# Spectral mixing with two ky a matmul in two column halves, and weights loaded a whole corner at a time

## The diff under test

The mixing takes two neighbouring ky in one matmul: 64 stationary columns (2 ky x 32 modes) against 128 moving columns (64 outputs x 2 ky). Two such matmuls go to the two column halves of the array, so 8 matmuls a slot replace 16, and one bank holds a slot. Half of each product (a ky with the other ky's weights) isn't used. Of the four 32-partition quarters of a bank ScalarE copies two and VectorE two, 256 elements each, into the place of that slot's own spectrum, in an order of ky that `idft_w` follows. Weights of a corner come in pieces of 16 outputs, with 16 KB runs, all of corner 1 in stage A and all of corner 2 after it. Eight slots are stored at a time, in 8 transfers with 512 B runs. The ring of tiles of the last stage is laid out anew, and the fetched modes are read with ky outside and output inside.

```diff
-WX = 8
-W_CHUNKS = 2 * MX // WX
-W_PLACE = (0, 1, 2, 0)
-MX_STORE = 4
+PIECE = 16
+PIECES = C // PIECE
+QUARTER = 4
+STORE_SLOTS = 8
...
+        head = sb("head", [P, 4 * NX, TILE])
+        xs = [head[:, i, :] for i in range(NX)]
+        sums = (head[:, NX:2 * NX, :].rearrange("p t n -> p (t n)")
+                .rearrange("p (k w c) -> p k w c", k=QD, w=WB))
+        mixed = spec[:].rearrange("p k y m -> p k (y m)")[:, :, 0:C * QUARTER]
+        weights = [head[:, t:t + 2 * NX, :].rearrange("p t n -> p (t n)").rearrange("p (o k) -> p o k", o=C)
+                   for t in (2 * NX, 0)]
...
-        raw = both[:, HC * RI * MY:].rearrange("p (r o k) -> p r o k", r=RI, o=HC)
+        raw_in_order = both[:, HC * RI * MY:].rearrange("p (r n) -> p r n", r=RI)
+        raw = raw_in_order.rearrange("p r (k o) -> p r o k", o=HC)
...
+        def quarter(slot, q):
+            lanes = slice(q * MODE, (q + 1) * MODE)
+            dst = mixed[lanes, slot].rearrange("p (j y o) -> p y j o", j=JJ, y=QUARTER)
+            src = m_bank[slot % 4][lanes].rearrange("p (y j o k) -> p y j o k", y=QUARTER, j=JJ, k=2)
+            return dst, src[:, :, :, :, q % 2]
...
-                sp.dma_start(wts[place][half * C:(half + 1) * C],
-                             w[:, :, xx:xx + WX, :].rearrange("i o x y -> i o (x y)")
-                             ).then_inc(w_in[place], 16)
+            def load_weights(i, piece):
+                for half, w in enumerate(((w1_re, w1_im), (w2_re, w2_im))[i]):
+                    o = slice(piece * PIECE, (piece + 1) * PIECE)
+                    sp.dma_start(weights[i][half * C:(half + 1) * C, o].rearrange("p o k -> p (o k)"),
+                                 w[:, o].rearrange("i o x y -> i (o x y)")).then_inc(w_in[i], 16)
...
+            sp.wait_ge(a_modes, B)
+            for piece in range(PIECES):
+                load_weights(1, piece)
+            def keep_mixed(first):
+                slots = slice(first, first + STORE_SLOTS)
+                sp.wait_ge(m_even, 2 * slots.stop)
+                sp.wait_ge(m_odd, 2 * slots.stop)
+                for q in range(QUAD):
+                    n = QUARTER * HC
+                    for jj in range(JJ):
+                        sp.dma_start(scratch[:, slots, jj, q * n:(q + 1) * n],
+                                     mixed[q * MODE:(q + 1) * MODE, slots, jj * n:(jj + 1) * n]).then_inc(m_out, 16)
+            for first in range(0, SLOTS, STORE_SLOTS):
+                keep_mixed(first)
+                if first + STORE_SLOTS == MX:
+                    for t in range(NX):
+                        load(0, t)
...
-                        for y in range(8):
-                            ky = 8 * half + y
-                            mm = pe.matmul(m_bank[g % 4][:, y * C:(y + 1) * C],
-                                           spec[:, slot, ky, :], wts[W_PLACE[j]][:, :, xx * MY + ky],
-                                           start=True, stop=True)
-                        mm.then_inc(m_mixed, 1)
+            for slot in range(SLOTS):
+                i, xx = (0, slot) if slot < MX else (1, SLOTS - 1 - slot)
+                if xx == (0, MX - 1)[i]:
+                    pe.wait_ge(w_in[i], 16 * 2 * PIECES)
+                if slot >= 4:
+                    pe.wait_ge(m_even, 2 * (slot - 3))
+                    pe.wait_ge(m_odd, 2 * (slot - 3))
+                for y in range(QUARTER):
+                    for j in range(2):
+                        ky = 2 * (QUARTER * j + y)
+                        k = xx * MY + ky
+                        mm = pe.matmul(m_bank[slot % 4][64 * j:64 * (j + 1), y * P:(y + 1) * P],
+                                       spec[:, slot, ky:ky + 2, :].rearrange("p y m -> p (y m)"),
+                                       weights[i][:, :, k:k + 2], start=True, stop=True)
+                mm.then_inc(m_mixed, 1)
...
-                act.wait_ge(m_mixed, g + 1)
-                if g % 8 == 0 and g >= 16:
-                    act.wait_ge(m_out[g // 8 % 2], 16 * (g // 16))
-                keep(g, nc.scalar.copy, m_even)
+            for slot in range(SLOTS):
+                act.wait_ge(m_mixed, slot + 1)
+                for q in (0, 2):
+                    dst, src = quarter(slot, q)
+                    nc.scalar.copy(dst, src).then_inc(m_even, 1)
```

More of the change, by code:

```diff
@@ L51 @@
 A_TILES = C // CH
-WX = 8
-W_CHUNKS = 2 * MX // WX
-W_PLACE = (0, 1, 2, 0)
-W_MODES = WX * MY // 8
-MX_STORE = 4
-STORES = 2 * MX // MX_STORE
+PIECE = 16
+PIECES = C // PIECE
+QUARTER = 4
+STORE_SLOTS = 8
 TILES = HH * W // TILE
@@ L120, in constants @@
     c["idft_h"] = np.tile(np.concatenate([np.cos(angle), -np.sin(angle)]), (JJ, 1))
-    angle = 2 * np.pi * (np.arange(MY)[:, None] * np.arange(W)[None, :] % W) / W
-    twice = np.where(np.arange(MY) > 0, 2.0, 1.0)[:, None] / (H * W)
+    order = np.arange(MY).reshape(2, QUARTER, 2).swapaxes(1, 2).ravel()
+    angle = 2 * np.pi * (order[:, None] * np.arange(W)[None, :] % W) / W
+    twice = np.where(order > 0, 2.0, 1.0)[:, None] / (H * W)
     e = np.concatenate([twice * np.cos(angle), -twice * np.sin(angle)]).astype(np.float32)
@@ L152, in sem @@
             return ctx.enter_context(nc.semaphore(name))
-        x_tiles = sb("x_tiles", [P, NX, TILE])
-        xs = [x_tiles[:, i, :] for i in range(NX)]
+        head = sb("head", [P, 4 * NX, TILE])
+        xs = [head[:, i, :] for i in range(NX)]
         idft_h = sb("idft_h", [P, 256])
@@ L167, in fno_layer @@
         dft_w = sb("dft_w", [P, WB, 64], stack=early)
-        sums = sb("sums", [P, QD, WB, SET], stack=early)
+        sums = (head[:, NX:2 * NX, :].rearrange("p t n -> p (t n)")
+                .rearrange("p (k w c) -> p k w c", k=QD, w=WB))
         cols = sb("cols", [P, KH, RI * MY], stack=early)
         spec = sb("spec", [P, SLOTS, MY, MODE], stack=early)
[L171 to L176, removed]
+        mixed = spec[:].rearrange("p k y m -> p k (y m)")[:, :, 0:C * QUARTER]
+        weights = [head[:, t:t + 2 * NX, :].rearrange("p t n -> p (t n)").rearrange("p (o k) -> p o k", o=C)
+                   for t in (2 * NX, 0)]
+        once = head[:, 2 * NX, :]
         dup = once[:, 0:P]
@@ L185, in fno_layer @@
         early.close()
-        home = sb("home", [P, TILES, TILE])
-        ring = xs + [home[:, t, :] for t in range(TILES)]
+        tail = sb("tail", [P, NX, TILE])
+        ring = [head[:, t, :] for t in (*range(2 * NX, 4 * NX), *range(2 * NX))] + [tail[:, t, :] for t in range(NX)]
         rows = [sb(f"row_modes{i}", [P, SL_ROWS, P], F32R) for i in range(2)]
@@ L197, in fno_layer @@
         var_eps, rstd, scale, shift = (small[:, i:i + 1] for i in range(4, 8))
-        scratch = nc.dram_tensor("mixed_modes", [RI * B, SLOTS, C * MY], F32).ap()
+        scratch = nc.dram_tensor("mixed_modes", [RI * B, SLOTS, JJ, HC * MY], F32).ap()
         ps_main = psum("ps_main", [P, 4, BANK])
@@ L214, in fno_layer @@
         ring_in = [sem(f"ring_in{i}") for i in range(RING)]
-        w_in = [sem(f"w_in{i}") for i in range(3)]
+        w_in = [sem(f"w_in{i}") for i in range(2)]
         a_sums = sem("a_sums")
@@ L224, in fno_layer @@
         m_odd = sem("m_odd")
-        m_out = [sem(f"m_out{i}") for i in range(2)]
+        m_out = sem("m_out")
         raw_in = sem("raw_in")
@@ L265, in fno_layer @@
         n_const = 12
-        m_bank = [ps_slice[0:MODE, 0, :], ps_slice[0:MODE, 1, :], ps_main[0:MODE, 3, :], ps_main[0:MODE, 2, :]]
+        m_bank = [ps_slice[:, 0, :], ps_slice[:, 1, :], ps_main[:, 3, :], ps_main[:, 2, :]]
+        def quarter(slot, q):
[3 more added lines that the diff above has]
+            return dst, src[:, :, :, :, q % 2]
         block = ctx.enter_context(nc.Block())
@@ L312, in load_image @@
                     load_tile(b, t)
-            between = [None, (0, 0), (0, 1), (2, 0), (2, 1)]
-            for i, chunk_half in enumerate(between):
-                if chunk_half == (2, 0):
+            for i in range(PIECES + 1):
+                if i == 1:
                     sp.wait_ge(setup_done, 5)
-                if chunk_half:
-                    weights(*chunk_half)
+                if i:
+                    load_weights(0, i - 1)
                 else:
                     load_image(0, NX)
-                with sp.Fori(max(B * i // len(between), 1), B * (i + 1) // len(between)) as b:
+                with sp.Fori(max(B * i // (PIECES + 1), 1), B * (i + 1) // (PIECES + 1)) as b:
                     load_image(b, 0)
@@ L334, in _ @@
             sp.wait_ge(a_sums, B * A_TILES)
[L335 to L350, removed]
+            sp.wait_ge(a_modes, B)
[15 more added lines that the diff above has]
+                        load(0, t)
             def fetch_modes(b):
-                src = scratch.rearrange("(r b) k n -> r b k n", r=2)
+                src = scratch.rearrange("(r b) k j n -> r b k j n", r=2)
                 for first in range(2):
@@ L357, in fetch_modes @@
                         for r in range(2):
```

(9 more changed lines are left out.)

## The computation

```python
x_ft = rfft2(x)                                                     # 16 x 16 modes are kept in each of two corners
top = einsum('bixy,ioxy->boxy', x_ft[:, :, :MX, :MY], w1)           # MX = MY = 16, complex, w1, w2: 64 x 64 x 16 x 16
bot = einsum('bixy,ioxy->boxy', x_ft[:, :, H - MX:, :MY], w2)
x_spec = irfft2(top and bot put in their corners, zero elsewhere)
h = gelu(x_spec + einsum('oi,bixy->boxy', conv_w, x) + conv_b + x)  # exact GELU
out = group_norm(h, 32 groups) * gn_w + gn_b
```

## Where the time went without the edit

| | |
|---|---|
| time of the profiled execution | 2526.83 us |
| its span | 2525.0 us |
| stage A ends (mixing matmuls begin) | 835.43 us |
| mixing matmuls end | 948.4 us |
| matmuls of image 0 begin (L493) | 959.03 us |
| TensorE busy | 2080.8 us, 82% |
| VectorE, ScalarE, GpSimd busy | 1707.2, 1029.7, 651.0 us |
| mean DMA rate | 332 GB/s |

### Its profile

The page is one execution under the profiler, slowest core; times in us unless marked ns, Lnnn a source line. Parts: engine busy times, 40 slices in busy tenths (PEclk is TensorE's granted clock), DMA queues, the critical chain, the costliest instruction groups (busy, mean ns, idle before and its releaser), DMA issues.

```text
span 2525.0 us, 31850 instructions
## 1 busy us (share of the span) xinstructions
PE 2080.8 (82%) x10308; PEld 1115.6 (44%) x10308; DVE 1707.2 (68%) x2244; ACT 1029.7 (41%) x1253; POOL 651.0 (26%) x306
## 2 busy tenths in 40 slices
PE   6867687676877897998998888989888998888891
PEld 1222222222322894555555544555555554555551
DVE  2423324332333115799899996999898999899895
ACT  0211112111121214665565554655655655655550
POOL 0000000000000003344444443444344444344340
PEclk9989999899999997999999988999999999999996
DMA  9999999999999757199999998999999999999998
GB/s 363 338 311 362 319 348 342 318 365 318 332 368 325 120 130 291 44 391 346 342 408 352 333 348 323 358 373 356 347 362 361 376 377 341 345 366 362 349 402 346
DMA packets 254157, 837.15 MB, mean 332 GB/s; under 512 B 19281, under 2 KB 52945, under 8 KB 188241
## 3 DMA queue, kind: packets, MB, share of 16 engines
q1 hardware_dynamic: 254032, 835.61, 91.8%
HBM read 562.91 MB, written 272.63 MB: 331 GB/s over the span
## 4 chain that ended last, share of the span: by engine, by line
DMA 45%; PE 27%; DVE 12%; issue 7%; SPq 5%; ACT 2%; POOL 1%; DVEq 0%; ACTq 0%; POOLq 0%
DMA out<-home 20%; DMA x_tiles<-in_x 16%; DMA out<-x_tiles 6%; PE ps_main L522 6%; PE ps_slice L426 6%; DVE stats L719 5%; PE ps_main L440 5%; SPq L281 3%; DVE row_modes L693 3%; DVE home L697 3%; PE ps_extra L426 2%; DMA home<-in_x 2%; PE ps_slice L472 2%; PE ps_main L472 2%; PE ps_main L526 2%
## 5 line engine op out<-in xcount | busy, mean ns | idle before, releaser
L522 PE MATMUL ps_main<-home,mix 128*128 128x512 f32 x1632 | 883.2, 623 | 104.2 <-DMA home<-in_x 76.0
L526 PE MATMUL ps_main<-idft_w,row_modes 128*128 128x256 f32 x2048 | 844.4, 494 | 0.0
L618 ACT ACTIVATE home<-ps_main,params 128x1024 f32<-128x1024 f32 x408 | 451.5, 1114 | 446.4 <-PE ps_main L526 444.1
L526 PEld LDWEIGHTS ps_main<-idft_w,row_modes 128*128 128x128 f32 x2048 | 399.8, 195 | 518.5 <-issue 518.5
L778 POOL CAST row_modes<-row_modes 32x2048 fp32r<-32x2048 f32 x128 | 254.9, 1991 | 1280.0 <-ACT row_modes L606 1262.7
L719 DVE BATCH_NORM_STATS2 stats<-home 128x6 f32<-128x512 f32 x816 | 504.5, 678 | 43.3 <-ACT home L618 43.1
L782 POOL CAST row_modes<-row_modes 32x2048 fp32r<-32x2048 f32 x128 | 354.2, 2767 | 318.0 <-DVE row_modes L693 312.4
L646 DVE STREAM_TRANSPOSE sums<-ps_slice 128x512 f32<-128x512 f32 x128 | 133.0, 1056 | 373.2 <-PE ps_main L440 231.9
L693 DVE TENSOR_TENSOR row_modes<-ps_slice,row_modes 32x512 fp32r<-32x512 f32 x512 | 352.7, 689 | 25.9 <-ACT row_modes L606 9.6
L426 PE MATMUL ps_slice<-x_tiles,dft_h 128*64 128x512 f32 x1024 | 254.2, 625 | 136.5 <-DMA x_tiles<-in_x 134.1
L606 ACT CAST row_modes<-ps_slice 32x512 fp32r<-32x512 f32 x512 | 308.6, 603 | 95.9 <-PE ps_slice L493 86.4
(11 more groups left out here) (50 smaller groups left out, 959.8 us busy)
## 6 DMA issues: line engine op xcount, KB each, us to landing
x_tiles<-in_x SPq DMA_DIRECT2D x512, 512.0 KB, 7.5
home<-in_x SPq DMA_DIRECT2D x204, 1024.0 KB, 9.0
out<-home SPq DMA_DIRECT2D x204, 1024.0 KB, 10.4
x_tiles<-in_x SPq DMA_DIRECT2D x52, 1024.0 KB, 8.5
out<-x_tiles SPq DMA_DIRECT2D x52, 1024.0 KB, 10.9
modes<-mixed_modes SPq DMA_DIRECT2D x128, 64.0 KB, 3.6
weights<-in_L_conv_w_re SPq DMA_DIRECT2D x3, 2048.0 KB, 20.1
weights<-in_L_conv_w_im SPq DMA_DIRECT2D x3, 2048.0 KB, 20.5
```

The costliest lines, as they stand in the source:

```text
L522: pe.matmul(bank, mix[:], ring[r][:, o:o + BANK], start=True, stop=True, skip_group_check=True)
L526: mm = pe.matmul(bank[:, a * W:(a + 1) * W], rows[sl % 2][:, row, :], idft_w[:], start=False, stop=True, skip_group_check=True)
L618: nc.scalar.activation(ring[r][:, o:o + GRP], ps_main[:, 2 * (g % 2):2 * (g % 2) + 2, :].rearrange("p a n -> p (a n)"), ACT.Gelu, bias=par ...
```

## Expected

The prediction took the three stages to run one after another, stage A bound by its loads and the mixing by TensorE alone. Its terms summed as 2515 - 32 - 55 + 5 = 2433 us, between 2405 and 2470.

## Measured

Change in run time: -3.2%.

The changed kernel takes 2433.18 us (median of 4 runs, 2428.33 to 2441.01) against 2515.34 us before (4 runs, 2506.57 to 2535.55): ratio 0.9681, 95% interval 0.9634 to 0.9727, 82 us less. The forecast was 2433 us. The total fits to the microsecond, but three of its terms do not. Some executions of a program on this chip are slow as a whole, and the ratios and intervals here are taken over the others alone, so a ratio need not be the quotient of two medians.

What follows compares the result with a forecast made beforehand.

Steps and rivals of the forecast that it cites:

- Stage A, 32 us forecast: Stage A, bound by its loads: four weight transfers cost about 37 us beyond their bytes; 16 KB runs bring back 32 us.
- the dip of the DMA rate beside a weight transfer: Stage A: a 2 MB weight transfer with short runs drops 357 GB/s to 314 and 335, costing 9 us.
- Mixing, 55 us forecast: Mixing, bound by TensorE alone: 512 records in place of 1024 take 56 to 60 us instead of 113, saving about 55 us.
- 110 to 118 ns a record: Mixing: pace assumed for the new 512 records, from the old mixing's 110 ns and the sums over w's 118 ns.
- some 38 us to land: Weights of corner 2 (8 MB), loaded after stage A: time they have to land, with no wait added.
- Store and fetch, 5 us forecast: After the mixing: the last store adds about 4 us, strided reads of the modes maybe 1 us.
- the 4 us that the forecast had added: Last store: eight issues in series in place of one that lands in 3.84 us, about 4 us added.
- The last stage, no change forecast: Last stage, the images: it keeps its work, so only savings before image 0 come off the end.

## Afterwards

### Why the total was right and the terms were not

**The main cause.** The mixing matmuls went from 113.0 us to 49.0 us, because two column halves of the array work side by side and because each matmul takes two ky. That is 64 of the 82 us. Without waits, two ky a matmul take it from 113 to 56 us and the two halves from 56 to 28 us. With the changed kernel's loads and copies kept but one ky a matmul in a single column quarter, the mixing took 113 us again at 110 ns a record (one record of TensorE; a float32 matmul is two) and the kernel 2510.3 us in one run, beside 2506.9 us for the kernel before. With two ky a matmul in a single half the mixing took 56 us, and the kernel 2459.2 us in one run.

**Stage A, 32 us forecast, about nothing measured.** The forecast read the dip of the DMA rate beside a weight transfer as the price of 512 B runs. That step failed. With 16 KB runs the rate dips as before (318 and 327 GB/s, before 314 and 335), and the mixing begins at 832.4 us in place of 835.4. Those 3 us lie within the spread of the runs: with the loads of before it began at 828.6 and 835.4 us in two traces, with 16 KB runs into 64 partitions at 824.8 to 832.4 us in five. The dip belongs to the destination: each transfer fills 64 partitions. Spread over all 128, with runs of the same 16 KB, the weights land at 395 to 436 GB/s, the dips are gone and the mixing begins at 804.6 us, 28 us earlier than in the changed kernel and 20 us earlier than in any of these seven. Into 64 partitions from contiguous memory they still come at 210 GB/s. The Trainium skill, "SBUF — State Buffer", section "Door 1: The DMA port swizzle (why `[64,N]` ≈ `[32,N]`)", says that DMA bandwidth goes by how many of 16 ports the partitions reach, and by its table partitions 0 to 63 reach 8 of them; the two rates here, one to two, agree. The Trainium skill, "DMA: Bandwidth & Descriptors", section "Latency and other measured facts", tells of row pitches of 2 MiB and more that slow copies (164 GB/s and less, 214 with the pitch padded); here 64 KB against 16 KB made no difference.

**Mixing, 55 us forecast, 64 us measured: right direction, wrong by two sizes.** The pace was forecast at 110 to 118 ns a record, read from the sums over w, which also use two column halves. The step that failed took their time for each record and left out the columns: they stream 272 moving columns a record in the mean, the mixing 128. By the column they foretell it well: 118 ns x 128/272 = 56 ns, and 55 ns was measured. The forecast's 110 ns are what two ky cost in one half, and there too it is the columns: 0.86 ns each, against 0.84 ns in the full-width matmuls. So what the two halves overlap at 128 columns is the streams themselves. With 64 columns it is more than that: a record in one quarter also takes 110 ns, twice what its columns take at that pace, and one ky a matmul in four quarters took 37 ns. The Trainium skill, "TensorEngine Tiling (Array Packing)", section "Theoretical Speedup", gives up to 2x for a small dimension of at most 64 and up to 4x for at most 32; measured were 110/55 = 2.0 and 110/37 = 3.0. Turns need not be strict: with four matmuls in a row in each half a record took 62 ns. What the other half of a 64-column record's time is, its weight load or a fixed cost, was not separated.

**A wait that was left out.** The forecast gave corner 2 of the weights some 38 us to land and added no wait. They took 42.7 us (issued at 822.1, landed at 864.8), so even at the forecast pace, with 28 to 30 us of mixing ahead of it, they would have come 2 to 4 us late. The quicker matmuls needed them 18 us after their start, at 850.4 us, so TensorE waited 14.5 us and then ran 2.7 us longer at the lower clock (granted 0.50, 1.2 GHz, after the wait). Matmuls at 55 ns alone would have saved 85 us; the wait and the slow start took 17 of them back, and some 3.5 us went at the first start and in one short gap.

**Store and fetch, 5 us forecast, 5 us measured.** From the end of the mixing to the first matmul of image 0 it was 10.6 us before and is 15.2 us now. The last eight slots are copied at 883.0 us, and their eight issues run one after another until 887.5 us, the 4 us that the forecast had added; the last one lands 2.9 us later. The copy with the strided read took 1.11 us where it took 0.62 us.

**The last stage, no change forecast.** Image 0 starts 62 us earlier: 3 in stage A, 64 in the mixing, less 5. The medians differ by 82 us, so some 20 us more come from a stage that was forecast to stay. Its length swings from run to run. In the eight traces of the changed kernel and its variants it was between 1526 us (one ky in four quarters) and 1566 us (128-partition loads), and in two of the old layout 1566 and 1562 us. Most images take 91 to 93 us and a few 95 to 104: in the profiled run before seven of 15 took 95 us or more, after the change two, and with the 128-partition loads, whose last stage is the changed kernel's, six. That last kernel reached image 0 another 41 us earlier, and its median is only 16 us lower. In the kernel before, moving 16 of its 20 tiles to multiples of 128 bytes changed nothing (ratio 1.0028, interval 0.998 to 1.0076); in the changed kernel the reverse shift left the last stage at 1535 us in the one trace, but the median of its runs, timed apart, was 20 us higher, so there the place of the tiles isn't excluded. What makes an image slow, and whether the new order of the ring makes it rarer, stays open. So the exact total is luck: 29 us too much in stage A stand against 9 us too little in the mixing and 20 us too little in the last stage.

### What to carry to other kernels

Price a matmul by its moving columns before its count: 0.84 to 0.86 ns a column in one column group and 0.43 to 0.44 ns in two held here from 128 to 512 columns. A record of 64 columns in one group still took 110 ns, so join neighbours until the columns set the pace, and put them in different column groups. When one stage gets quicker, work out anew when each load is needed: weights that took 42.7 us to land were needed 28 us after their issue, a wait of 14.5 us. Judge a slow transfer by how many partitions it fills before the length of its runs.

### What was not expected of the hardware

- Float32 transfers into 64 partitions ran at 210 to 223 GB/s at a DMA share near 1.0, and into 128 at 395 to 436 GB/s, both with runs of 16 KB; 512 B runs into 64 partitions were at about 200 GB/s. A full DMA share doesn't tell the rate.
- TensorE at 37 ns a record stopped five times for 1.4 to 4.9 us with nothing to wait for ("issue", 17 us in all), most of it while weights filled the queues (217 GB/s at a share of 1.02). At 55 ns, beside the same transfers, there was one such gap of 1.6 us, and none with the 128-partition loads. That its instructions came late is a guess; no run isolates it.
